# Two ticks' transposes at a time, emptied by one instruction of 1024 columns; hi and lo parts made by GpSimd

## The chip, the core and the metric

One core of a Trainium2 chip runs the kernel. The engines run their own programs in order and meet through semaphores: TensorE (PE, its weight loads PEld), VectorE (DVE), ScalarE (ACT), GpSimd (POOL) and SyncE (SP), which here issues the DMAs. The metric is the device time of the core in microseconds.

## The reference

A graph attention block: layer norm and ReLU, 16 heads of width 32, an adjacency matrix added twice to the scores, and a residual sum. B = 8 batches, N = 1024 rows, D = 512.

```python
h = jnp.maximum(_layernorm(x, axis=-1), 0.0)
q, k, v = (split_heads(h @ W.T) for W in (Wq, Wk, Wv))
a = jnp.einsum('bhnd,bhmd->bhnm', q, k) * D ** (-0.5) + (adj + adj)[:, None]
a = jnp.where(jnp.any(a != 0, axis=-1, keepdims=True), a, -jnp.inf)
p = jnp.where(jnp.isnan(softmax(a)), 0.0, softmax(a))
o = jnp.einsum('bhnm,bhmd->bhnd', p, v)
x = x + merge_heads(o) @ Wo.T
```

## The kernel before

**Tiles and ticks.** The 16 heads go in four groups g = 0 to 3 of J = 4 heads, and a batch's work in 256 ticks, 64 to a group and 8 to a tile of 128 rows (t = 0 to 7). Batch 0 and batch 7 are written out, batches 1 to 6 are a loop; the program of every engine runs over the same ticks. In an even tick PE makes the scores of one head and one tile, two matmuls of 512 columns into one of two buffers in PSUM (L529). DVE adds twice adj to them in place and finds the row maximum (L810, 1024 columns). ACT takes the exponential into `probs` in the odd tick (L650).

**Transposes.** Ten ticks later (`T_LAG`) the 128x512 block mi (0 to 7) of a finished tile is transposed: in each tick four transposes of 128x128 (L494) into one of the two PSUM banks of `blockT`, by turns. One instruction of 512 columns empties a bank into one of 11 rooms of `probsT`: DVE for the blocks 1, 3 and 7 (L819), ACT for the other five (L619). A transpose waits until its own bank, filled two ticks before, has been emptied (`brought`). Once in 8 ticks PE multiplies a tile's eight blocks with v into `o_acc` (L504, 64 matmuls): a PV pass, in ticks 3, 11, 19 and so on.

**Side units.** All else that needs TensorE goes through one PSUM bank, `side`, in units that a table (`plan`) gives to ticks. hT: a transposed block of the normalised rows, for the next batch (group 3). k, q, vT: projections for the next group (or the next batch), four parts of three matmuls each (L464), one part or two in a tick. v: vT transposed back. rT, rB: the reciprocal row sums, transposed and spread. o: the output projection of the batch before (group 0, eight units of two ticks, L480). Within a tick, PE's order was scores, transposes, side part, PV pass. The first part of a unit waits until the unit before it has been retired (`side_retired`).

**Retiring.** k, q and hT are split into a rounded hi part (ACT, L575, L597, L608) and a lo part, the rest (DVE, L701, L706, which reads `side` too); after both, `side` is free. For k and q, 16 DMAs each (SP) then stack the parts from `part_hi`, `part_lo` into `k_stack` or `q_stack`, and the next split waits for these DMAs. vT and v are copied by ACT; rT, rB and o are retired by DVE (L712, L717, L721). GpSimd only finds the reciprocal deviation of the layer norm (L871, L874). ACT and DVE do what a tick holds in this order: max (DVE), eviction, exponential (ACT), smaller steps, retiring.

Three names for what follows. A *step* is two ticks, from one score pair to the next: 32 in a group, 128 in a batch. *Pair* 0 to 3 are the blocks 0 and 1, 2 and 3, 4 and 5, 6 and 7 of a tile. A *part* is one part of a side unit.

The two places that set what a transpose waits for:

```python
if mi >= 2:
    brought(pe, tile, mi - 2)
else:
    brought(pe, tile - 1, mi + 6)
```

## Time and profile before

| | us |
|---|---|
| median of 3 runs | 3057.93 (3057.47 to 3060.61) |
| the profiled execution | 3053.76 |
| its span, first to last instruction | 3051.9 |

| engine | busy, us | share of the span |
|---|---|---|
| PE | 2887.2 | 95% |
| DVE | 2072.9 | 68% |
| ACT | 2085.9 | 68% |
| POOL | 51.5 | 2% |

Busy time of PE is counted from modelled ends of pipelined matmuls, so 95% does not say that it could not do more. How long a piece of the program takes is read from the distance between two starts on PE in the timeline. The rows are those of one execution.

### The profile page before, as it was taken

The numbers are of one execution on the slowest core, as the hardware profiler recorded it, in microseconds if no ns is written. First come the engines' busy times: TensorE is split into PE (matmuls) and PEld (weight loads), VectorE is DVE, ScalarE is ACT, GpSimd is POOL, SyncE is SP. The second block draws the span as 40 slices with busy tenths as digits, with TensorE's granted clock in tenths as the row PEclk, the third lists the DMA queues.
The fourth block names the chain that finished last, engine by engine and source line by source line (L and its number), as shares of the span: only waits on it lengthen the run. The fifth ranks groups of instructions, "written<-read, shape, count | busy, mean of one in ns | idle before, by whom it ended". The sixth has DMA issues, their size and how long they took to land.

```text
span 3051.9 us, 83148 instructions
## 1 busy us (share of the span) xinstructions
PE 2887.2 (95%) x30272; PEld 2272.9 (74%) x30272; DVE 2072.9 (68%) x3781; ACT 2085.9 (68%) x3716; POOL 51.5 (2%) x132
## 2 busy tenths in 40 slices
PE   6999999999999999999899998999989999999998
PEld 4777777777677776777777777777776777777775
DVE  5667766777567775677756777567775677756774
ACT  4677756777567774777747776577765777657774
POOL 0000000000000000000000000000000000000000
PEclk8999999999999999999999999999999999999999
DMA  7333333224322243223432234322343233432221
GB/s 243 116 80 77 113 115 86 75 71 123 106 81 72 74 134 93 82 67 78 139 88 81 67 88 126 95 74 70 92 119 98 71 77 91 128 89 70 67 54 43
DMA packets 235489, 283.29 MB, mean 93 GB/s; under 512 B 38544, under 2 KB 133904, under 8 KB 234288
## 3 DMA queue, kind: packets, MB, share of 16 engines
q1 hardware_dynamic: 235056, 277.63, 32.6%
q8 instruction: 257, 4.21, 0.6%
q14 instruction: 176, 1.44, 0.2%
HBM read 120.19 MB, written 23.07 MB: 47 GB/s over the span
## 4 chain that ended last, share of the span: by engine, by line
PE 81%; issue 8%; ACT 5%; DVE 4%; SPq 1%; DMA 1%; ACTq 0%; DVEq 0%; POOL 0%; POOLq 0%
PE blockT L494 23%; PE side L464 17%; PE o_acc L504 16%; PE scores L529 15%; PE side L480 7%; ACT probs L650 3%; DVE probsT L819 2%; PE side L475 1%; PE scores L480 1%; ACT probsT L619 1%; SPq L331 1%; DVE hT_lo L706 1%; ACT part_hi L597 1%; ACT hT_hi L575 1%; ACT part_hi L608 0%
## 5 line engine op out<-in xcount | busy, mean ns | idle before, releaser
L810 DVE CUSTOM_DVE_ANT_0 scores<-scores,adj_sb 128x1024 f32<-128x1024 f32 x1024 | 1257.7, 1228 | 671.6 <-PE scores L529 666.4
L650 ACT ACTIVATE probs<-scores,neg_max 128x1024 f32<-128x1024 f32 x1024 | 1145.6, 1119 | 194.4 <-DVE neg_max L810 151.7
L494 PE MATMUL blockT<-ident,probs 128*128 128x128 f32 x8192 | 1177.7, 275 | 52.3 <-DVE probsT L819 47.5
L494 PEld LDWEIGHTS blockT<-ident,probs 128*128 128x128 f32 x8192 | 967.9, 141 | 319.2 <-DVE probsT L819 78.6
L619 ACT ACTIVATE probsT<-blockT 128x512 f32<-128x512 f32 x1280 | 757.3, 600 | 611.7 <-PE blockT L494 587.2
L529 PE MATMUL scores<-k_stack,q_stack 128*128 128x512 f32 x2048 | 736.6, 441 | 61.1 <-issue 26.8
L464 PE MATMUL side<-hT_hi,w_part 128*128 128x512 f32 x1488 | 622.9, 432 | 3.4 <-DMA w_part<-wv_split 3.4
L819 DVE COPY probsT<-blockT 128x512 f32<-128x512 f32 x768 | 525.8, 685 | 107.8 <-PE blockT L494 99.0
L504 PE MATMUL o_acc<-probsT,v_sb 128*32 128x128 f32 x16384 | 500.3, 274 | 0.0
L504 PEld LDWEIGHTS o_acc<-probsT,v_sb 128*32 128x32 f32 x16384 | 431.6, 110 | 62.3 <-issue 60.3
L529 PEld LDWEIGHTS scores<-k_stack,q_stack 128*128 128x128 f32 x2048 | 330.4, 190 | 197.7 <-issue 97.6
L464 PEld LDWEIGHTS side<-hT_hi,w_part 128*128 128x128 f32 x1488 | 283.3, 190 | 41.8 <-issue 3.6
L464 PE MATMUL side<-hT_lo,w_part 128*128 128x512 f32 x744 | 293.3, 394 | 0.0
L480 PE MATMUL side<-wo_sb,oT 128*128 128x512 f32 x448 | 214.1, 600 | 2.4 <-DVE part_lo L701 1.8
L650 ACT ACTIVATION_READ_ACCUMULATOR probs<-scores,neg_max 128x1 f32 x1024 | 207.1, 202 | 0.0
L464 PEld LDWEIGHTS side<-hT_lo,w_part 128*128 128x128 f32 x744 | 143.6, 193 | 5.7
L810 DVE DVE_READ_ACCUMULATOR2_ANT neg_max<- 128x1 f32 x1024 | 144.6, 141 | 0.0
L701 DVE SCALAR_TENSOR_TENSOR part_lo<-side,part_hi 128x512 fp32r<-128x512 f32 x124 | 85.5, 690 | 76.9 <-ACT part_hi L608 44.3
L480 PEld LDWEIGHTS side<-wo_sb,oT 128*128 128x128 f32 x448 | 76.2, 190 | 62.0 <-issue 53.6
L721 DVE TENSOR_TENSOR xbuf<-side,xbuf 128x512 f32<-128x512 f32 x56 | 38.8, 692 | 64.4 <-PE side L480 64.4
L625 ACT ACTIVATE oT<-o_acc 128x512 f32<-128x512 f32 x64 | 38.3, 599 | 33.3 <-PE o_acc L504 32.8
L871 POOL TENSOR_SCALAR var_eps<-moments 128x1 f32<-128x1 f32 x64 | 14.7, 230 | 2540.8 <-DVE moments L680 2540.7
(62 smaller groups left out, 838.2 us busy)
## 6 DMA issues: line engine op xcount, KB each, us to landing
xbuf<-in_x SPq DMA_DIRECT2D x128, 256.0 KB, 3.2
adj_sb<-in_adj SPq DMA_DIRECT2D x64, 512.0 KB, 4.2
k_stack<-part_hi SPq DMA_DIRECT2D x504, 64.0 KB, 2.0
k_stack<-part_lo SPq DMA_DIRECT2D x504, 64.0 KB, 2.0
q_stack<-part_hi SPq DMA_DIRECT2D x504, 64.0 KB, 2.0
q_stack<-part_lo SPq DMA_DIRECT2D x504, 64.0 KB, 2.0
out<-xbuf SPq DMA_DIRECT2D x64, 256.0 KB, 2.1
w_part<-wk_split SPq DMA_DIRECT2D x31, 512.0 KB, 4.4
```

What stands on the lines that cost most here:

```text
L464: last = nc.tensor.matmul(bank[:, :], weights[w], h[:, p, c * D:(c + 1) * D], start=p == 0 and i == 0, stop=p == KC - 1 and i == 2)
L480: last = nc.tensor.matmul(bank[:, :], oT[:, p, c * P:(c + 1) * P], wo_sb[:, p, :], start=p == 0, stop=p == KC - 1)
L494: last = nc.tensor.transpose(blockT[:, mi % 2, j * P:(j + 1) * P], probs[:, t % 2, j, mi * P:(mi + 1) * P], ident[:, :])
L504: last = nc.tensor.matmul(o_acc[j * HD:(j + 1) * HD, (t % 4) * P:(t % 4 + 1) * P], v_sb[:, gi % 2, mi, j * HD:(j + 1) * HD], probsT[:, roo ...
L529: mm = nc.tensor.matmul(scores[:, s % 2, c * D:(c + 1) * D], q_stack[:, j, t * P:(t + 1) * P], k_stack[:, g % 2, j, c * D:(c + 1) * D], st ...
L619: nc.scalar.activation(probsT[:, room(i), :], blockT[:, mi % 2, :], ACT.Copy).then_inc(act_brought, 1)
L625: nc.scalar.activation(oT[:, half_index // 2 % G, half_index % 2 * D:(half_index % 2 + 1) * D], o_acc[:, :], ACT.Copy).then_inc(o_brought, 1)
L650: nc.scalar.activation(probs[:, t % 2, j, :], scores[:, s % 2, :], ACT.Exp, bias=neg_max[:, g % 2, t * J + j:t * J + j + 1], scale=-1.0, a ...
L701: nc.vector.scalar_tensor_tensor(parts[1], bank[:, :], 1.0 if kind == "k" else SCALE / 2, parts[0].bitcast(F32), ALU.mult, ALU.subtract).t ...
L721: nc.vector.tensor_tensor(xbuf[:, c % 4, :], bank[:, :], xbuf[:, c % 4, :], ALU.add).then_inc(side_retired, 1)
L810: nc.vector.tensor_tensor_reduce(out=scores[:, s % 2, :], in0=scores[:, s % 2, :], in1=adj_sb[:, t, :], scale=-2.0, scalar=BIG, op0=ALU.ad ...
L819: nc.vector.tensor_copy(probsT[:, room(i), :], blockT[:, m % 2, :]).then_inc(dve_brought, 1)
```

## The change

PE: the transposes of two ticks, eight in a row, are issued in the odd tick, behind the side parts of both ticks (and ahead of the PV pass); `T_LAG` in effect is 11. They wait for the eviction of the pair before. Evictions: one instruction of 1024 columns empties both banks, ACT for the pairs 0 and 2 (ticks 3 and 7 of every eight), DVE for the pairs 1 and 3 (ticks 5 and 1). `probsT` has 10 rooms in place of 11. Splits in the loop over ticks: ACT copies `side` into a new SBUF tensor `raw` and frees the bank; GpSimd makes the hi part (a copy that rounds) and the lo part (a subtraction) from `raw`. ACT's next such copy waits until GpSimd is done with the one before; it no longer waits for the stacking DMAs, GpSimd does. SP's stacking DMAs wait for GpSimd. The table `RETIRE_AT` puts every retiring at the end of its own tick, as it was. The splits ahead of the first tick stay with ACT and DVE. GpSimd's program, a loop over tiles before, now runs over ticks.

```diff
-ROOMS = 11
-DVE_BLOCKS = (1, 3, 7)
+ROOMS = 10
+DVE_PAIRS = (1, 3)
+ACT_PAIRS = tuple(n for n in range(4) if n not in DVE_PAIRS)
+RETIRE_AT = {"ACT": {0: (0, 1), 1: (0, 1)}, "DVE": {0: (0, 1), 1: (0, 1)}}
...
+        raw = sb("raw", [P, D])
...
         def brought(eng, i_tile, mi):
-            if mi in DVE_BLOCKS:
...
+            pair = mi // 2
+            mine, done = ((DVE_PAIRS, dve_brought) if pair in DVE_PAIRS else (ACT_PAIRS, act_brought))
+            wait(eng, done, i_tile * len(mine) + mine.index(pair) + 1)
...
                 else:
-                    brought(pe, tile - 1, mi + 6)
+                    brought(pe, tile - 1, 6)
...
-                    i = tick - T_LAG
-                    if not (first and i < 0) and i < BSLOTS:
-                        transposes(b * G * T + i // 8, i // 8 % T, i % 8)
                     for s, gu, u, p, end in PLAN:
...
                         side_part(bb, gg, u, p, end, unit_index(b, first, last, gu, u))
+                    i = tick - T_LAG - 1
+                    if i % 2 == 0 and not (first and i < 0) and i < BSLOTS:
+                        transposes(b * G * T + i // 8, i // 8 % T, i % 8)
+                        transposes(b * G * T + i // 8, i // 8 % T, i % 8 + 1)
...
+            def retire(b, gu, unit, index):
+                kind, c = unit
+                act.wait_ge(side_computed, index + 1)
+                if kind in SPLIT:
+                    wait(act, raw_parted, part_index(b, gu, unit))
+                if kind == "hT":
+                    nc.scalar.activation(raw[:, :], side[:, :], ACT.Relu).then_inc(side_retired, 1)
+                elif kind == "k":
+                    nc.scalar.activation(raw[:, :], side[:, :], ACT.Copy).then_inc(side_retired, 1)
...
             def bring(b, i):
                 tile, mi = b * G * T + i // 8, i % 8
-                act.wait_ge(block_done, tile * 8 + mi + 1)
...
-                nc.scalar.activation(probsT[:, room(i), :], blockT[:, mi % 2, :], ACT.Copy).then_inc(act_brought, 1)
+                act.wait_ge(block_done, tile * 8 + mi + 2)
+                wait(act, pv_done, b * BSLOTS + before_in_room(i + 1) + 1)
+                nc.scalar.activation(probsT[:, room(i):room(i) + 2, :], blockT[:, :, :], ACT.Copy
+                                     ).then_inc(act_brought, 1)
...
-                        nc.vector.tensor_copy(probsT[:, room(i), :], blockT[:, m % 2, :]).then_inc(dve_brought, 1)
...
+                        nc.vector.tensor_copy(probsT[:, room(i):room(i) + 2, :], blockT[:, :, :]
+                                              ).then_inc(dve_brought, 1)
...
+            def split(b, g, unit, index):
+                wait_apart(pool, side_retired, index + 1)
...
+                nc.gpsimd.tensor_copy(hi, whole).then_inc(raw_rounded, 1)
+                wait_apart(pool, raw_rounded, n + 1)
+                nc.gpsimd.tensor_tensor(lo, whole, hi.bitcast(F32), ALU.subtract).then_inc(raw_parted, 1)
```

**On PE, group 1 of the first batch, ticks 16 and 17**, a step with two parts of the k unit (three matmuls each). Before:

```order
L529 MATMUL scores<-k_stack,q_stack 128x512 x2
L494 MATMUL blockT<-ident,probs 128x128 x4
L464 MATMUL side<-hT_hi,w_part 128x512
L464 MATMUL side<-hT_lo,w_part 128x512
L464 MATMUL side<-hT_hi,w_part 128x512
L494 MATMUL blockT<-ident,probs 128x128 x4
```

With the change:

```order
L549 MATMUL scores<-k_stack,q_stack 128x512 x2
L484 MATMUL side<-hT_hi,w_part 128x512
L484 MATMUL side<-hT_lo,w_part 128x512
L484 MATMUL side<-hT_hi,w_part 128x512 x2
L484 MATMUL side<-hT_lo,w_part 128x512
L484 MATMUL side<-hT_hi,w_part 128x512
L514 MATMUL blockT<-ident,probs 128x128 x8
```

The second tick's transposes came between the two parts, and the step ended with a part; now both parts follow the scores and all eight transposes end the step.

**On PE, the same group, ticks 12 to 15**: rB in tick 13 (the four matmuls with `pick`) and the first part of k in tick 15. Before:

```order
L529 MATMUL scores<-k_stack,q_stack 128x512 x2
L494 MATMUL blockT<-ident,probs 128x128 x8
L475 MATMUL side<-rT,pick 128x128 x4
L529 MATMUL scores<-k_stack,q_stack 128x512 x2
L494 MATMUL blockT<-ident,probs 128x128 x8
L464 MATMUL side<-hT_hi,w_part 128x512
```

With the change:

```order
L549 MATMUL scores<-k_stack,q_stack 128x512 x2
L495 MATMUL side<-rT,pick 128x128 x4
L514 MATMUL blockT<-ident,probs 128x128 x8
L549 MATMUL scores<-k_stack,q_stack 128x512 x2
L484 MATMUL side<-hT_hi,w_part 128x512
L484 MATMUL side<-hT_lo,w_part 128x512
```

Each side unit has moved from behind the transposes of its odd tick to ahead of them, so the transposes of a step now stand behind whatever its side part waits for.

**On DVE, the same ticks**, where the instruction that writes `oT` from `side` retires rB. Before:

```order
L819 COPY probsT<-blockT 128x512
L810 ISA scores,neg_max<-scores,adj_sb 128x1024
L810 ISA neg_max 128x1
L819 COPY probsT<-blockT 128x512
L717 TENSOR_TENSOR oT<-side,oT 128x512
```

With the change:

```order
L831 ISA scores,neg_max<-scores,adj_sb 128x1024
L831 ISA neg_max 128x1
L841 COPY probsT<-blockT 128x1024
L738 TENSOR_TENSOR oT<-side,oT 128x512
L831 ISA scores,neg_max<-scores,adj_sb 128x1024
```

The retiring still stands behind the eviction of its tick; the eviction ahead of it now has 1024 columns and belongs to transposes that PE issues after rB.

## Rows read from the trace of the kernel before

**Rows 1.** The page's busy part: busy us, share of the span, instructions.

```profile
PE 2887.2 (95%) x30272; PEld 2272.9 (74%) x30272; DVE 2072.9 (68%) x3781; ACT 2085.9 (68%) x3716; POOL 51.5 (2%) x132
```

**Rows 2.** Groups by line: busy us, mean ns of one, idle before and what ended it.

```profile
L810 DVE CUSTOM_DVE_ANT_0 scores<-scores,adj_sb 128x1024 f32<-128x1024 f32 x1024 | 1257.7, 1228 | 671.6 <-PE scores L529 666.4 <-issue 2.2
...
L650 ACT ACTIVATE probs<-scores,neg_max 128x1024 f32<-128x1024 f32 x1024 | 1145.6, 1119 | 194.4 <-DVE neg_max L810 151.7 <-PE blockT L494 35.9
...
L619 ACT ACTIVATE probsT<-blockT 128x512 f32<-128x512 f32 x1280 | 757.3, 600 | 611.7 <-PE blockT L494 587.2 <-PE o_acc L504 24.1
...
L819 DVE COPY probsT<-blockT 128x512 f32<-128x512 f32 x768 | 525.8, 685 | 107.8 <-PE blockT L494 99.0 <-PE o_acc L504 8.7
...
L701 DVE SCALAR_TENSOR_TENSOR part_lo<-side,part_hi 128x512 fp32r<-128x512 f32 x124 | 85.5, 690 | 76.9 <-ACT part_hi L608 44.3 <-ACT part_hi L597 32.6
...
L874 POOL TENSOR_TENSOR rstd<-var_eps,half 128x1 f32<-128x1 f32 x64 | 36.6, 572 | 5.3
```

**Rows 3.** Timeline without side work, group 2: start us, us, engine, instruction, idle before.

```profile
1795.96 0.73 PE L529 MATMUL scores<-k_stack,q_stack 128*128 128x512 f32 x2
...
1796.53 1.03 PE L494 MATMUL blockT<-ident,probs 128*128 128x128 f32 x8
1796.88 1.23 DVE L810 CUSTOM_DVE_ANT_0 scores<-scores,adj_sb 128x1024 f32<-128x1024 f32 x1 [1.52 <-PE scores L529]
1797.17 0.60 ACT L619 ACTIVATE probsT<-blockT 128x512 f32<-128x512 f32 x1 [1.71 <-PE blockT L494]
...
1797.32 0.72 PE L529 MATMUL scores<-k_stack,q_stack 128*128 128x512 f32 x2
...
1797.88 0.60 PE L494 MATMUL blockT<-ident,probs 128*128 128x128 f32 x4
...
1798.03 0.69 DVE L819 COPY probsT<-blockT 128x512 f32<-128x512 f32 x1
...
1798.78 0.66 PE L494 MATMUL blockT<-ident,probs 128*128 128x128 f32 x4 [0.30 <-DVE probsT L819]
...
1803.08 1.95 PE L504 MATMUL o_acc<-probsT,v_sb 128*32 128x128 f32 x64
...
1804.96 0.73 PE L529 MATMUL scores<-k_stack,q_stack 128*128 128x512 f32 x2
...
1805.53 1.03 PE L494 MATMUL blockT<-ident,probs 128*128 128x128 f32 x8
...
1806.25 0.60 ACT L619 ACTIVATE probsT<-blockT 128x512 f32<-128x512 f32 x1 [1.25 <-PE blockT L494]
```

**Rows 4.** Idle time ahead of blockT's instructions, by what ended it (us, times).

```profile
  DVE probsT L819: 126.0, 216
```

**Rows 5.** Timeline, group 2: start of a step with two side parts, and of the next.

```profile
1744.61 0.64 PE L529 MATMUL scores<-k_stack,q_stack 128*128 128x512 f32 x2
...
1747.35 0.64 PE L529 MATMUL scores<-k_stack,q_stack 128*128 128x512 f32 x2
```

**Rows 6.** Timeline, group 0: start of a step with an o unit, and of the next.

```profile
1540.10 1.03 PE L529 MATMUL scores<-k_stack,q_stack 128*128 128x512 f32 x2
...
1545.15 1.02 PE L529 MATMUL scores<-k_stack,q_stack 128*128 128x512 f32 x2
```

**Rows 7.** Groups 0, 1, 3 and a start of batch 4: us, busy (instructions), PEclk, DMA.

```profile
1525.25:1638.80 113.55, 111.72 (x987) 81.12 (x987) 65.31 (x115) 62.24 (x111) 0.00 (x0) 0.97 0.29 81
1638.80:1723.63 84.83, 81.48 (x923) 66.41 (x923) 59.81 (x109) 63.82 (x115) 0.00 (x0) 1.00 0.31 82
...
1808.47:1904.69 96.22, 85.40 (x955) 70.49 (x955) 69.36 (x130) 69.90 (x126) 3.17 (x8) 0.99 0.44 128
...
1525.25:1530.53 5.28, 5.28 (x17) 4.40 (x17) 1.98 (x3) 1.80 (x3) 0.00 (x0) 0.50 0.04 11
```

**Rows 8.** Timeline, the start of batch 4.

```profile
1526.26 1.91 PE L494 MATMUL blockT<-ident,probs 128*128 128x128 f32 x8
```

**Rows 9.** Timeline on PE, the first scores of batch 5.

```profile
1904.69 0.79 PE L529 MATMUL scores<-k_stack,q_stack 128*128 128x512 f32 x1 [6.33 <-issue]
```

More of the change, by code:

```diff
@@ L293, in units_ending, with units_due @@
             return [(g, u) for s, g, u, _, end in PLAN if s == tick and end and exists(g, u, first, last)]
+        def units_due(tick, place, first, last, engine):
+            return [gu for late in (1, 0) for gu in units_ending(tick - late, first, last)
+                    if (gu[1][0] in BY_ACT) == (engine == "ACT")
+                    and RETIRE_AT[engine][(tick - late) % 2] == (late, place)]
         @block.sync
@@ L569, in _, with retire_head @@
         def _(act):
-            def retire(b, g, unit, index, hi=part[0], head=False, bank=side[:, :]):
-                kind, c = unit
+            def retire_head(n):
+                (kind, c), bank = HEAD[n], head_bank(n)
+                hi = first_part.get(HEAD[n], part)[0]
+                act.wait_ge(side_computed, n + 1)
                 if kind == "hT":
-                    act.wait_ge(side_computed, index + 1)
                     nc.scalar.activation(hT_hi[:, :, c * P:(c + 1) * P],
@@ L608, in retire @@
                     nc.scalar.activation(hi, bank[:, :], ACT.Copy, scale=SCALE / 2).then_inc(hi_split, 1)
-            def stacked(parts, count):
-                for j in range(J):
-                    wait(act, parts[j], count * 16 * 4)
+            def retire(b, gu, unit, index):
[7 more added lines that the diff above has]
+                    nc.scalar.activation(raw[:, :], side[:, :], ACT.Copy).then_inc(side_retired, 1)
+                elif kind == "q":
+                    nc.scalar.activation(raw[:, :], side[:, :], ACT.Copy, scale=SCALE / 2).then_inc(side_retired, 1)
+                else:
+                    nc.scalar.activation(v_sb[:, fed(b, gu, unit)[1] % 2, c * 4:(c + 1) * 4, :],
+                                         side[:, :].rearrange("p (i n) -> p i n", i=4), ACT.Copy
+                                         ).then_inc(side_retired, 1)
@@ L636, in _, with sides @@
                     split_w(SPLIT_AT[n])
-                retire(0, 0, unit, n, first_part.get(unit, part)[0], head=True, bank=head_bank(n))
+                retire_head(n)
+            def sides(b, tick, place, first, last):
+                for gu, u in units_due(tick, place, first, last, "ACT"):
+                    retire(b, gu, u, unit_index(b, first, last, gu, u))
             def body(b, first, last):
@@ L641, in body @@
                     g, t, mi = tick // SLOTS, tick % SLOTS // 8, tick % 8
-                    i = tick - T_LAG
-                    if i % 8 not in DVE_BLOCKS and not (first and i < 0) and i < BSLOTS:
+                    sides(b, tick, 0, first, last)
+                    i = tick - T_LAG - 1
+                    if i % 2 == 0 and i % 8 // 2 in ACT_PAIRS and not (first and i < 0) and i < BSLOTS:
                         bring(b, i)
@@ L660, in body @@
                         bring_o(hh, (b * BSLOTS) + i + 1, o_used)
-                    for gu, u in units_ending(tick, first, last):
-                        bb, gg = fed(b, gu, u) if u[0] in ("k", "q", "vT", "v") else (b, gu)
-                        retire(bb, gg, u, unit_index(b, first, last, gu, u))
+                    sides(b, tick, 1, first, last)
             bodies(act, body, lambda: None)
@@ new lines, in _, with body @@
+            for t in range(T):
+                find_rstd(0, t)
+            def body(b, first, last):
+                for tick in range(BSLOTS):
+                    if not last:
+                        for t, slots in enumerate(NORM_AT):
+                            if slots[1] == tick:
+                                find_rstd(b + 1, t)
+                    for gu, u in units_ending(tick, first, last):
+                        if u[0] in SPLIT:
+                            split(b, gu, u, unit_index(b, first, last, gu, u))
```

128 lines of the change are left out of this document (66 added, 62 removed).

## The prediction

> **What bounds the kernel now.** I read the busy shares first: PE 95%, DVE and ACT 68% each [rows 1]. That looks like a kernel with nothing to gain away from TensorE, but the busy time of PE is modelled, so the second look is at the distance from one score pair to the next, which I call a step (two ticks). In a stretch without side work one step takes 1.36 us when nothing is waited for (1795.96 to 1797.32 in [rows 3]): a pair of score matmuls (0.57 to the first transpose) and eight transposes (the other 0.79). A PV pass adds 1.88 (3.24 in all, from the same kind of step: 1.36 + 64 matmuls, 1803.08 to 1804.96). Four steps and one pass are then 4 x 1.36 + 1.88 = 7.3 us of TensorE, and they take 9.00 (1795.96 to 1804.96). So in stretches without side work PE waits a fifth of the time, and for what is seen in the same rows: a transpose starts 0.06 us after the eviction of its bank (COPY 1798.03 + 0.69, transpose 1798.78), and 126 us of engine idle time near blockT's instructions ended with DVE's evictions [rows 4]. In steps with two side parts PE is the bound: 1744.61 to 1747.35 is 2.74 us, without a wait [rows 5]. That the kernel is at two limits by turns, TensorE where there is side work and the path transpose, eviction, next transpose where there is none, is what the change has to be judged by.
>
> **The change part by part.**
>
> *Transposes in pairs.* Before, a transpose group of one bank waited for the eviction of the same bank, issued two ticks earlier; the other bank's eviction ran beside it. Now eight transposes fill both banks, one instruction empties both, and the next eight wait for it. That is one loop per step: eight transposes (1.03, the row at 1805.53; from a standing start a little more, as four take 0.66 at 1798.78 and 0.60 at 1797.88; I take 1.04), the wake of the evicting engine, the eviction of 1024 columns, the wake of PE. The wakes: ACT began 0.64 after the start of the eight at 1796.53, that is 0.04 after its four ended at 0.60, and 0.72 after those at 1805.53, that is 0.12; I take 0.08. PE's is 0.06 [rows 3]. No eviction of 1024 columns stands in the trace. On ACT the nearest row is the exponential, 1024 columns from PSUM, 1.12, and I take that; its bounds are 1.20 (two of 600) and as far below, say 1.0, for a copy without a row sum. On DVE the bounds are 1.2 and 1.37 (two of 685), the nearest row the max of 1024 columns at 1.23; I take 1.22 [rows 2]. The loop is 1.04 + 0.08 + 1.12 + 0.06 = 2.30 us with ACT and 2.40 with DVE, 2.35 on average, since pairs alternate. Beside it PE does the score pair and any side parts of the step: 0.57 + 0.79 = 1.36 without a side part, 2.11 with one (0.75), 2.75 with two. So a step without a side part or with one goes to 2.35, a step with two stays at 2.75. In the step behind a PV pass (the pass comes behind pair 0's transposes) PE has 3.24 plus its side parts, which hides the loop.
>
> The larger instruction was meant to save fixed time on ACT and DVE: 1280 x 0.60 + 768 x 0.685 = 1294 us of evictions [rows 2] become 512 x 1.12 + 512 x 1.22 = 1198, 96 us of engine time. The Trainium skill, page Perfetto Trace Analysis, section Optimizing Scalar/DVE Operations, says that larger operations can improve throughput if the engine is saturated, and that where these engines only cause bubbles elsewhere, breaking instructions up may let work complete sooner. ACT and DVE at 68% are not saturated, so the trace puts this case under the second half; the first half is the rival Relief below.
>
> *Groups 1 and 2* (84.83 us now for group 1 [rows 7], and group 2 has the same work) have 32 steps: 20 with at most one part and no pass before (20 x 2.35 = 47.0), 4 with two parts (11.0), 8 behind a pass (8 x 3.24 = 25.9, and side work in them: three of one part, two of two, one rB of about 0.6, in all 5.6). Sum 89.5. To this comes a wait behind DVE's own max: in a step behind a pass without side work, max starts 0.92 after the scores and holds DVE for 1.15 (1796.88 to 1798.03), 2.07 in all, while the transposes end at 0.57 + 1.04 + 0.08 = 1.69; 0.4 twice, 0.8.
>
> *Side units that DVE retires.* The side part now comes ahead of the transposes of its odd tick, and DVE's program has the eviction of that tick ahead of the retiring. Where that pair is DVE's (1 and 3), the side bank comes free 1.12 + 1.22 + 0.69 = 3.0 us after the transposes began (0.69 as any DVE instruction of 512 columns [rows 2]), and the next side unit, if it stands in the next step, holds PE: queued behind it are that step's transposes. rB(1) at tick 13 ahead of k(0) at 15: 3.0 + 0.75 against 2.35, 1.4 us; rT(0) at 49 ahead of rB(0) at 51: 0.8 us. Groups 1 and 2: 89.5 + 0.8 + 2.2 = 92.5, **7.7 us more each**.
>
> *Group 0* (113.55 now, with the slow clock of its start [rows 7]). An o unit has a step of 5.05 (1540.10 to 1545.15 [rows 6]); I take 4.9, since four changes between transposes and matmuls become two. Six such steps 29.4, two behind a pass 13.6, the six others behind one 26.1, eight of two parts at 2.8 with 1.9 for the slow clock 24.3, ten at 2.35 23.5: 116.9. DVE's order costs here where an o or rB ends in ticks 5, 9, 13, 33 and 41 with a unit in the next step: 1.65 + 0.9 + 3 x 1.7 = 7.65; max 0.4. Sum 125, **11.5 more**.
>
> *Group 3* (96.22 [rows 7]; its end holds the pause between batches, 6.33 us of PE idle [rows 9], 5.8 more than a step without side work waits anyway, and I leave it as it is). 15 steps at 2.35 (35.3), nine with two parts (25), eight behind a pass (29.1), 5.8, max 0.8, rT before rB 0.8. The hT units stand in every second tick, and before, they cost PE waits for DVE's second part. Now the side bank is free after ACT's copy, but ACT's next copy waits for GpSimd's two instructions on the one raw buffer, and behind that copy ACT's evictions and exponentials queue.
>
> *GpSimd.* It has only one-column instructions in the trace, 0.57 us for a TENSOR_TENSOR; that bounds an instruction of 512 columns from below, and from above I take three times DVE's 0.69, 2.1 (an estimate). I take 1.1 each, nearer to DVE's row, 2.2 per split [rows 2]. With ACT's 0.60 and wakes that is 2.9 to 3.0 per hT against steps of 2.35: some 2 us a batch. Of 2.2 us per k or q split, nothing is on the path: the stacking DMAs (16 issues on SP) start a microsecond or so later, ahead of scores that are 18 ticks away or more. Group 3: 98.8, **2.5 more**. The Trainium skill, page GPSIMD Engine Reference, section Elementwise — side-by-side cycle accounting, gives 4497 ns for an fp32 tensor_tensor of 2048 columns; a quarter, about 1.1 us, is an estimate from that page.
>
> DVE loses 124 + 64 second parts (85.5 us of them in the row of part_lo [rows 2]). As it is not the bound where the loop is, that buys nothing by itself.
>
> *The sum.* An inner batch: 11.5 + 2 x 7.7 + 2.5 = 29.4; six of them 176. The first batch has no o units: I count 22. The last has no side work in most of group 3, eight times four steps at 3.24 + 2.80 + 2.30 + 2.40 = 10.74 instead of 9.00, 14 in place of 2.5: 41. In all 239 us on the profiled execution's 3053.76: 3293. The median of the runs is 4 us above the profiled execution, so about **3300 us**, 8% slower. The forecast's own bounds: 65 loop steps a batch, 520 in all, by -0.1 to +0.12 us for the evictions (-52, +62); DVE's order half as dear (-51); GpSimd free or at 2.1 each (-14, +90).
>
> **The rivals.** *Relief (faster).* DVE's and ACT's queues, not the wakes, set today's waits, and with the second parts gone from DVE every step falls to PE's time. Group 1 would be 32 x 1.36 + 8 x 1.88 + 20.7 of side work = 79.3, 5.5 less; with the same in the other groups 32 x 5.5 = 176, and the time **2880**. It decides only where eviction and wakes fit beside the score pair and the side parts: 2.11 - 1.04 = 1.07 us for a step with one part, 0.32 for one without; 600 or 685 ns for half the columns [rows 2] speak against it. The rule that fits here is on the same page of the Trainium skill (Optimizing Tensor Performance, Matmuls): rotate matmul groups through PSUM banks so that one eviction overlaps the next group; it speaks against this change, and by it the time is the forecast's.
>
> *GpSimd is slow.* If a split takes 4.2 us, an hT step goes to 5.0, six of them a batch at 2.1 over what I counted: 16 a batch with what queues on ACT, **3390**.
>
> *The clock falls.* After the pause between batches TensorE runs at 0.50 of full speed, its lower level of 1.2 GHz, and eight transposes take 1.91 [rows 7, 8]. If the loop's gaps of about 1 us in each step brought this on, four steps without side work would take 3 x 3.2 (1.91 in place of 1.04) and 2 x 3.24 behind the pass, 16.1 instead of 10.74; some 44 such fours make 235 us on top: **3535**. Against it: group 1 holds 1.00 with waits of a similar kind [rows 7].
>
> *Nothing to tell.* The waits saved on side units and the new ones cancel: about 3058.
>
> **How the numbers follow.** Forecast 0.70, slow GpSimd 0.12, clock 0.07, relief 0.08, nothing to tell 0.03. A measurement of this kernel tells 0.2% from no change. Faster 0.08, same 0.03, slower 0.89. The range takes the forecast's bounds, not all added at once, and slow GpSimd: 3190 to 3420; outside lie the clock, relief, the cancelling case and the forecast's tails.
>
> **What would show it.** Right: in steps without side work the transposes start 2.3 to 2.4 us apart, each just behind an eviction of 1.1 to 1.25 us; four such steps take 10.7; group 1 takes 92 to 93, group 0 about 125; DVE's and ACT's busy shares fall and PE's too; PE waits at side matmuls for DVE at ticks 6, 15, 35, 43. Wrong: evictions near 0.7 us, or side steps that carry the evictions without a gap; GpSimd instructions over 2 us with ACT waiting for them; a granted clock under 0.95 inside the groups.

## The result and the profile after

| | us |
|---|---|
| changed kernel, median of 4 runs | 3429.59 (3426.51 to 3432.14) |
| kernel before, beside it | 3057.70 (3054.83 to 3060.61) |
| ratio | 1.1216 [1.1196, 1.1235] |

The changed kernel is 12.2% slower, 372 us; forecast were 8% and 239 us. The time is 130 us above the forecast and 10 us above the end of its range. The sign and the mechanism held; the sum was too small.

The busy part of the page, the answer to [rows 1]:

```profile
PE 2976.4 (87%) x30272; PEld 2284.0 (67%) x30272; DVE 2130.1 (62%) x3345; ACT 1910.4 (56%) x2948; POOL 394.0 (12%) x492
```

No engine became the bound: every share but POOL's fell, while the time rose. So most of the loss is waiting: PE's idle time grew from 165 us (3051.9 - 2887.2) to 448 (3424.7 - 2976.4), and the rest of the difference lies in its busy time, whose ends are modelled. The groups by line (busy us, mean ns of one, idle time just before and what ended it), the answer to [rows 2]:

```profile
L514 PE MATMUL blockT<-ident,probs 128*128 128x128 f32 x8192 | 1097.1, 277 | 224.7 <-DVE probsT L841 163.6
...
L636 ACT ACTIVATE probsT<-blockT 128x1024 f32<-128x1024 f32 x512 | 524.8, 1025 | 793.3 <-PE blockT L514 770.5
L841 DVE COPY probsT<-blockT 128x1024 f32<-128x1024 f32 x512 | 626.2, 1223 | 313.7 <-PE blockT L514 313.1
...
L924 POOL TENSOR_TENSOR part_lo<-raw,part_hi 128x512 fp32r<-128x512 f32 x124 | 158.6, 1279 | 19.5 <-POOL part_hi L922 17.3
```

The evictions did get cheaper: 524.8 + 626.2 = 1151 us of engine time where 1294 stood (count times mean in both), 143 us less. That saved nothing, because both engines wait for PE's transposes (770.5 and 313.1 us) and PE for them. The waits ahead of blockT's instructions, against the 126.0 us of [rows 4]. This view adds idle time ahead of a matmul to idle time ahead of its weight load, and so counts most waits of PE twice; ahead of the matmuls alone, DVE's eviction ends 163.6 us, and 47.5 before:

```profile
  DVE probsT L841: 331.4, 361
  ACT probsT L636: 126.1, 226
  ACT probs L673: 105.6, 112
```

Four steps without side work (start us, us, engine, instruction, idle before), to be read against [rows 3]:

```profile
1913.80 0.73 PE L549 MATMUL scores<-k_stack,q_stack 128*128 128x512 f32 x2
...
1914.37 1.03 PE L514 MATMUL blockT<-ident,probs 128*128 128x128 f32 x8
1914.72 1.23 DVE L831 CUSTOM_DVE_ANT_0 scores<-scores,adj_sb 128x1024 f32<-128x1024 f32 x1 [2.73 <-PE scores L549]
...
1915.87 1.22 DVE L841 COPY probsT<-blockT 128x1024 f32<-128x1024 f32 x1
...
1917.15 1.09 PE L514 MATMUL blockT<-ident,probs 128*128 128x128 f32 x8 [1.27 <-DVE probsT L841]
...
1917.99 0.71 PE L549 MATMUL scores<-k_stack,q_stack 128*128 128x512 f32 x2
...
1918.35 1.02 ACT L636 ACTIVATE probsT<-blockT 128x1024 f32<-128x1024 f32 x1 [1.10 <-PE blockT L514]
...
1919.43 1.09 PE L514 MATMUL blockT<-ident,probs 128*128 128x128 f32 x8 [0.72 <-ACT probsT L636]
...
1920.65 1.23 DVE L841 COPY probsT<-blockT 128x1024 f32<-128x1024 f32 x1 [0.46 <-PE blockT L514]
...
1922.02 1.06 PE L514 MATMUL blockT<-ident,probs 128*128 128x128 f32 x8 [0.76 <-DVE probsT L841]
...
1923.01 1.95 PE L524 MATMUL o_acc<-probsT,v_sb 128*32 128x128 f32 x64
...
1924.90 0.73 PE L549 MATMUL scores<-k_stack,q_stack 128*128 128x512 f32 x2
...
1925.47 0.38 PE L514 MATMUL blockT<-ident,probs 128*128 128x128 f32 x2
```

Read the starts of the transposes: 1914.37, 1917.15, 1919.43, 1922.02, 1925.47. Between two of them stands one eviction and nothing overlaps it but the score pair and, in the last stretch, the PV pass. The four steps take 11.10 us (1913.80 to 1924.90), forecast 10.74, before 9.00.

Batch 4 by group (us, busy times, PEclk, DMA share, GB/s), the answer to [rows 7]:

```profile
1704.40:1832.94 128.54, 112.73 (x987) 81.00 (x987) 67.53 (x103) 56.31 (x87) 7.54 (x8) 0.98 0.26 72
1832.94:1929.09 96.15, 84.82 (x925) 66.34 (x924) 62.88 (x97) 58.32 (x90) 7.56 (x8) 1.00 0.28 73
1929.09:2025.34 96.25, 84.86 (x926) 66.32 (x924) 67.02 (x109) 58.33 (x90) 10.73 (x16) 1.00 0.24 62
2025.34:2127.57 102.23, 87.02 (x957) 70.30 (x956) 66.91 (x110) 65.00 (x101) 26.18 (x32) 0.99 0.42 120
```

Forecast were 125, 92.5, 92.5 and 98.8. Every group is 3.4 to 3.8 us over, at a granted clock of 0.98 to 1.00 (0.97 to 1.00 in [rows 7]): the miss of this batch is spread evenly over its groups.

### The profile page after: what moved, and what is told of

Its sections match the earlier page's. It is cut to its first block, busy times and chain, and to the rows that moved or that the text cites. A ratio compares the mean times of both kernels' runs of the same rounds, so it can differ in the third digit from the quotient of the medians.

```text
span 3424.7 us, 80402 instructions
## 1 busy us (share of the span) xinstructions
PE 2976.4 (87%) x30272; PEld 2284.0 (67%) x30272; DVE 2130.1 (62%) x3345; ACT 1910.4 (56%) x2948; POOL 394.0 (12%) x492
## 3 DMA queue, kind: packets, MB, share of 16 engines
q14 instruction: 156, 1.28, 0.1%
## 4 chain that ended last, share of the span: by engine, by line
PE 73%; DVE 11%; issue 8%; ACT 4%; SPq 2%; POOL 1%; DMA 1%; DVEq 1%; ACTq 0%; POOLq 0%
PE blockT L514 26%; PE side L484 14%; PE o_acc L524 14%; PE scores L549 10%; DVE probsT L841 7%; PE side L500 6%; ACT probsT L636 2%; SPq L348 1%; PE side L495 1%; PE scores L500 1%; ACT probs L673 1%; DVE scores L831 1%; POOL hT_lo L924 1%; DVE xbuf L742 1%; DVE rinv_parts L774 1%
## 5 line engine op out<-in xcount | busy, mean ns | idle before, releaser
L831 DVE CUSTOM_DVE_ANT_0 scores<-scores,adj_sb 128x1024 f32<-128x1024 f32 x1024 | 1255.9, 1227 | 891.5 <-PE scores L549 889.1
L514 PE MATMUL blockT<-ident,probs 128*128 128x128 f32 x8192 | 1097.1, 277 | 224.7 <-DVE probsT L841 163.6
L514 PEld LDWEIGHTS blockT<-ident,probs 128*128 128x128 f32 x8192 | 924.4, 142 | 480.3 <-DVE probsT L841 167.7
L636 ACT ACTIVATE probsT<-blockT 128x1024 f32<-128x1024 f32 x512 | 524.8, 1025 | 793.3 <-PE blockT L514 770.5
L841 DVE COPY probsT<-blockT 128x1024 f32<-128x1024 f32 x512 | 626.2, 1223 | 313.7 <-PE blockT L514 313.1
L484 PE MATMUL side<-hT_hi,w_part 128*128 128x512 f32 x1488 | 558.5, 403 | 73.3 <-DVE oT L738 35.9
L549 PEld LDWEIGHTS scores<-k_stack,q_stack 128*128 128x128 f32 x2048 | 311.3, 192 | 120.5 <-issue 81.3
L922 POOL CAST part_hi<-raw 128x512 fp32r<-128x512 f32 x124 | 76.0, 613 | 2457.5 <-ACT raw L626 1541.0
L924 POOL TENSOR_TENSOR part_lo<-raw,part_hi 128x512 fp32r<-128x512 f32 x124 | 158.6, 1279 | 19.5 <-POOL part_hi L922 17.3
L628 ACT ACTIVATE v_sb<-side 128x512 f32<-128x512 f32 x124 | 74.6, 602 | 50.3 <-PE side L484 47.5
L924 POOL TENSOR_TENSOR hT_lo<-raw,hT_hi 128x512 fp32r<-128x512 f32 x56 | 71.5, 1277 | 9.3 <-POOL hT_hi L922 8.6
```

Source lines behind the costliest of these rows:

```text
L484: last = nc.tensor.matmul(bank[:, :], weights[w], h[:, p, c * D:(c + 1) * D], start=p == 0 and i == 0, stop=p == KC - 1 and i == 2)
L514: last = nc.tensor.transpose(blockT[:, mi % 2, j * P:(j + 1) * P], probs[:, t % 2, j, mi * P:(mi + 1) * P], ident[:, :])
L549: mm = nc.tensor.matmul(scores[:, s % 2, c * D:(c + 1) * D], q_stack[:, j, t * P:(t + 1) * P], k_stack[:, g % 2, j, c * D:(c + 1) * D], st ...
L628: nc.scalar.activation(v_sb[:, fed(b, gu, unit)[1] % 2, c * 4:(c + 1) * 4, :], side[:, :].rearrange("p (i n) -> p i n", i=4), ACT.Copy).th ...
L636: nc.scalar.activation(probsT[:, room(i):room(i) + 2, :], blockT[:, :, :], ACT.Copy).then_inc(act_brought, 1)
L831: nc.vector.tensor_tensor_reduce(out=scores[:, s % 2, :], in0=scores[:, s % 2, :], in1=adj_sb[:, t, :], scale=-2.0, scalar=BIG, op0=ALU.ad ...
```

## The experiments: parts of the change taken back

Ratios are to the kernel before, run on the same chip, with a 95% interval.

**two_evictions**: the changed kernel, but each bank emptied by its own instruction, as soon as its own four transposes are done, and each bank's next four wait for that one alone.

```diff
-            wait(eng, done, i_tile * len(mine) + mine.index(pair) + 1)
+            wait(eng, done, (i_tile * len(mine) + mine.index(pair)) * 2 + mi % 2 + 1)
...
-                act.wait_ge(block_done, tile * 8 + mi + 2)
-                wait(act, pv_done, b * BSLOTS + before_in_room(i + 1) + 1)
-                nc.scalar.activation(probsT[:, room(i):room(i) + 2, :], blockT[:, :, :], ACT.Copy
-                                     ).then_inc(act_brought, 1)
+                for n in range(2):
+                    act.wait_ge(block_done, tile * 8 + mi + n + 1)
...
+                    nc.scalar.activation(probsT[:, room(i + n), :], blockT[:, n, :], ACT.Copy
+                                         ).then_inc(act_brought, 1)
```

> The changed kernel with one edit: each bank of a pair is emptied by its own instruction of 512 columns, both on the pair's engine, and the transposes of a bank wait for that bank alone. Pairs, side parts ahead of transposes and GpSimd's parts stay. Theory (the single instruction for both banks closes a loop of transposes, eviction, transposes): on ACT the first bank is empty 0.60 + 0.12 + 0.60 = 1.3 us after the first transpose starts and the second at 1.9, so the loop shrinks from 2.28 to 2.59 us to about 1.5 to 1.7; four steps without side work go from 11.10 to between 8.5 and 9.3 us, group 1 from 96.2 to 86 to 89, the whole to about 3190 (3120 to 3260). Rival (side parts ahead of the transposes together with DVE's order, or GpSimd, carry the loss): four steps stay above 10.5 and the time above 3370.

Measured: 3206.93 us, 1.0486 [1.0468, 1.0503]. 223 of the 372 us are gone. In the timeline of this kernel, a place without side work:

```profile
1887.36 1.20 ACT L637 ACTIVATE probsT<-blockT 128x512 f32<-128x512 f32 x2
...
1887.60 0.71 PE L549 MATMUL scores<-k_stack,q_stack 128*128 128x512 f32 x2
...
1888.14 1.12 PE L514 MATMUL blockT<-ident,probs 128*128 128x128 f32 x8
```

ACT is busy with the two banks until 1888.56, and the next transposes start at 1888.14: bank 0 is refilled while bank 1 is emptied. That overlap is what the single instruction removes.

**two_evictions_same_loop**: again two instructions of 512 columns, but both start after all eight transposes, and the next eight wait for both. It tells the size of the instruction from the loop of waits.

```diff
-                    brought(pe, tile, mi - 2)
+                    brought(pe, tile, mi - 2 | 1)
...
+                for n in range(2):
+                    act.wait_ge(block_done, tile * 8 + mi + 2)
...
+                    nc.scalar.activation(probsT[:, room(i + n), :], blockT[:, n, :], ACT.Copy
+                                         ).then_inc(act_brought, 1)
```

> The changed kernel with one edit: two instructions of 512 columns in place of one of 1024, but they start only when all eight transposes are done, and the next transposes wait for the second. Theory (the loss is the loop of waits, not the size of the instruction): the loop is as long as before the edit or longer, 1.09 + 0.11 + 0.60 + 0.50 + 0.06 = 2.36 us with ACT (2.28 now) and about 2.65 with DVE (2.59 now); the whole 3430 to 3490. Rival (the instruction of 1024 columns does the harm, by holding its engine's queue): like the run with two evictions that are waited for bank by bank, 3200 to 3280.

Measured: 3458.53 us, 1.1307 [1.1288, 1.1325].

```profile
2034.14 1.08 ACT L637 ACTIVATE probsT<-blockT 128x512 f32<-128x512 f32 x2 [1.17 <-PE blockT L514]
...
2035.28 1.09 PE L514 MATMUL blockT<-ident,probs 128*128 128x128 f32 x8 [0.79 <-ACT probsT L637]
```

The same 512-column instructions as in two_evictions, and 252 us more. So it is the loop and not the size. The size is worth a little: two take 1.08 us on ACT where one takes 1.025, and this kernel is 29 us slower than the changed one.

**dve_retires_first**: the changed kernel with DVE's retiring ahead of its eviction in odd ticks.

```diff
-RETIRE_AT = {"ACT": {0: (0, 1), 1: (0, 1)}, "DVE": {0: (0, 1), 1: (0, 1)}}
+RETIRE_AT = {"ACT": {0: (0, 1), 1: (0, 1)}, "DVE": {0: (0, 1), 1: (0, 0)}}
```

> The changed kernel with one number of its table changed: in odd ticks DVE retires rT, rB and o ahead of the eviction of that tick. Theory (a side unit that ends in an odd tick of a DVE pair is held until the eviction behind it is done): the steps behind it lose 1.5 to 2.5 us each, five in group 0, two in the other groups; some 14 us a batch, 100 us in all: 3325 (3290 to 3370). In group 1, ticks 14 and 15 go from 3.84 to about 2.5. Rival (the side bank's waits come from elsewhere, GpSimd or the reciprocal chain): less than 25 us of change.

Measured: 3328.75 us, 1.0889 [1.0871, 1.0907], 101 us less than with the change. The place that the prediction priced at 1.4 us, rB(1) ahead of k(0) in group 1. The changed kernel:

```profile
1853.37 1.09 PE L514 MATMUL blockT<-ident,probs 128*128 128x128 f32 x8
...
1854.21 0.71 PE L549 MATMUL scores<-k_stack,q_stack 128*128 128x512 f32 x2
...
1854.58 1.23 DVE L841 COPY probsT<-blockT 128x1024 f32<-128x1024 f32 x1 [0.26 <-PE blockT L514]
...
1855.73 0.68 DVE L738 TENSOR_TENSOR oT<-side,oT 128x512 f32<-128x512 f32 x1
...
1856.46 0.50 PE L484 MATMUL side<-hT_hi,w_part 128*128 128x512 f32 x1 [1.54 <-DVE oT L738]
```

With DVE retiring first:

```profile
1797.02 0.68 DVE L738 TENSOR_TENSOR oT<-side,oT 128x512 f32<-128x512 f32 x1
1797.05 0.71 PE L549 MATMUL scores<-k_stack,q_stack 128*128 128x512 f32 x2
...
1797.62 1.21 DVE L841 COPY probsT<-blockT 128x1024 f32<-128x1024 f32 x1
1797.76 0.19 PEld L484 LDWEIGHTS side<-hT_hi,w_part 128*128 128x128 f32 x1 [0.44 <-DVE oT L738]
```

In the first, PE's transposes are behind a side matmul, the matmul behind the retiring, the retiring behind an eviction of other transposes. In the first the side matmul's weights come 2.25 us after the scores began (1854.21 to 1856.46), in the second 0.71 (1797.05 to 1797.76).

**splits_by_act_dve**: the changed kernel with the parts made by ACT and DVE again, as before.

```diff
-                            stack_k((gu + 1) % 2, u[1], raw_parted, part_index(b, gu, u) + 1)
+                            stack_k((gu + 1) % 2, u[1], side_retired, index + 1)
...
-                    nc.scalar.activation(raw[:, :], side[:, :], ACT.Copy).then_inc(side_retired, 1)
+                    nc.scalar.activation(part_hi[:, :], side[:, :], ACT.Copy).then_inc(hi_split, 1)
...
-                        if u[0] in SPLIT:
-                            split(b, gu, u, unit_index(b, first, last, gu, u))
+                        pass
```

> The changed kernel with GpSimd's part undone: ACT makes the hi parts and DVE the lo parts from the side bank, as before the change; pairs, the eviction of 1024 columns and the order on TensorE stay. Theory (GpSimd costs through its own 1.9 us per split where hT units follow one another, and through DVE's instructions of 16 columns that took up to 1.26 us in place of 0.17 beside it, which rT waits for): these instructions return to 0.17, the 92 us of idle time ahead of rT's matmul shrink to under 15, and the whole falls by 20 to 80 us, less what DVE's 180 lo parts cost behind max and eviction: 3340 to 3430. Rival A (GpSimd is the main cause): under 3250. Rival B (GpSimd's parts were a gain that the loop covers): above 3440.

Measured: 3426.11 us, 1.1215 [1.1196, 1.1235], the changed kernel's time. Losses and gains cancel, and the largest that the steps show (numbered from 0 in each group of batch 4) are these. Step 17 of group 1 takes 5.31 us in place of 4.38, as DVE's second part is back ahead of an eviction. PE's waits for DVE ahead of rT's matmuls fall from 38.3 to 18.4 us; they were expected to vanish all but a few, so about half of them come from DVE's own queue. And step 15 of group 3 goes from 3.96 to 2.99 us, as PE no longer waits for GpSimd's last hT_lo, which it does in the changed kernel:

```profile
2072.40 0.51 PE L484 MATMUL side<-hT_hi,w_part 128*128 128x512 f32 x1 [1.65 <-POOL hT_lo L924]
```

**after_rinv_early**: the changed kernel with DVE's reciprocal row sums, five small instructions ahead of rT, two ticks earlier.

```diff
-                        step = tick - (s - INVERT_STEPS - 1)
+                        step = tick - (s - INVERT_STEPS - 3)
```

> The changed kernel with one edit: DVE makes the reciprocal row sums (the short steps ahead of rT) two ticks earlier. Theory: PE really stands at rT for DVE, because these steps are queued on DVE behind evictions of 1024 columns and beside GpSimd's subtractions; in the changed kernel's trace 92 us of PE's idle time end with these steps. Two ticks earlier they are done in time, and most of the 92 us that is not the loop's own wait goes: about 3390 us (3350 to 3410). Rival: the wait at rT only takes the place of the loop's wait behind it, and the time stays at 3420 to 3435 us.

Measured: 3395.42 us, 1.1106 [1.1087, 1.1124], 34 us less than with the change. The row of rT's transposes, of the changed kernel:

```profile
L492 PE MATMUL side<-ident,rinv_parts 128*32 128x128 f32 x64 | 17.9, 279 | 56.4 <-DVE rinv_parts L778 38.3 <-DVE xbuf L742 11.7 <-ACT v_sb L628 6.3
```

and with the early steps:

```profile
L492 PE MATMUL side<-ident,rinv_parts 128*32 128x128 f32 x64 | 17.5, 273 | 17.5 <-DVE xbuf L742 11.1 <-ACT v_sb L628 6.4
```

L778, the last of the five, no longer ends any wait. The 92 us of the expectation are 38.3 ahead of the matmuls and 53.8 ahead of their weight loads, for the most part the same waits on two tracks, so PE had lost 38.3. Of the 34 us that come back, distances between score pairs put 20 in group 0 and 3 each in groups 1 and 2, where most of the 10.6 and 11.6 us of these waits lay beside the loop's own.

## The experiments: pairs of transposes without the loop

**two_evictions_dve_first** puts two_evictions and dve_retires_first together (both diffs above).

> The changed kernel with both edits that helped: each bank emptied by its own instruction and waited for alone (3207 alone), and DVE's retiring ahead of its eviction in odd ticks (3329 alone, 101 less than 3430). Theory (the two waits are separate): what the second edit saves shrinks a little, since the evictions ahead of a retiring then start earlier: 1.3 to 1.7 us in five steps of group 0, 1.4 and 0.8 in groups 1 and 2: 80 to 95 us, the whole 3110 to 3130. Rival (they are the same wait): 3180 or more.

Measured: 3139.86 us, 1.0267 [1.0250, 1.0284], a little above what was expected: behind two_evictions DVE's order is worth 67 us, not 101, presumably since an eviction of one bank ahead of the retiring is shorter.

**both_engines**: as the last, and in every pair ACT empties bank 0 while DVE empties bank 1.

```diff
-            pair = mi // 2
-            mine, done = ((DVE_PAIRS, dve_brought) if pair in DVE_PAIRS else (ACT_PAIRS, act_brought))
-            wait(eng, done, i_tile * len(mine) + mine.index(pair) + 1)
+            wait(eng, (act_brought, dve_brought)[mi % 2], i_tile * 4 + mi // 2 + 1)
...
+                nc.scalar.activation(probsT[:, room(i), :], blockT[:, 0, :], ACT.Copy).then_inc(act_brought, 1)
...
+                        nc.vector.tensor_copy(probsT[:, room(i + 1), :], blockT[:, 1, :]).then_inc(dve_brought, 1)
```

> A version meant to beat both: the changed kernel with ACT emptying the first bank of every pair and DVE the second, 512 columns each, side by side; transposes wait for their own bank; DVE retires ahead of its eviction. Theory: the loop of a bank is 0.60 + 0.12 + 0.60 or 0.69 + 0.06 = 1.4 to 1.5 us, little over TensorE's 1.36 for a step without side work; DVE's queue (max 1.15, eviction 0.61) and ACT's (eviction 0.5, exponential 1.1) need 1.6 to 1.76 a step. Four steps without side work 7.6 to 8.4 (9.00 before the change), group 1 79 to 83, the whole 2960 to 3040. Rival (the side parts ahead of the transposes cost as such): group 1 above 86 and the whole above 3080.

Measured: 3067.88 us, 1.0029 [1.0016, 1.0041]; the expected gain over the kernel before did not come. Its group 1 takes 83.9 us, less than the 84.83 of [rows 7], but PE waits 44.3 us for the reciprocal steps ahead of rT's matmuls (87 with the waits ahead of their weight loads).

**both_engines_rinv_early**: the same with these steps two ticks earlier.

> Transposes of two ticks together, bank 0 emptied by ACT and bank 1 by DVE, with DVE retiring ahead of its eviction, and now with the reciprocal steps of DVE two ticks earlier. Theory: what kept that kernel at the time of the kernel before were some 87 us of waits at rT for these steps; with half of them gone about 3025 us (3000 to 3050). Rival: the waits are taken by the evictions behind them, and the time stays at 3060 to 3075 us.

Measured: 3037.71 us, 0.9933 [0.9917, 0.9950]. The waits at rT for DVE are gone, 30 us come back, and the kernel is 0.7% faster than before.

## The experiments: GpSimd without the pairs

**gpsimd_alone**: the kernel before, with the parts made by GpSimd (and 10 rooms), transposes and evictions as they were.

```diff
-                    nc.scalar.activation(part_hi[:, :], side[:, :], ACT.Copy).then_inc(hi_split, 1)
+                    nc.scalar.activation(raw[:, :], side[:, :], ACT.Copy).then_inc(side_retired, 1)
...
+                nc.gpsimd.tensor_copy(hi, whole).then_inc(raw_rounded, 1)
+                wait_apart(pool, raw_rounded, n + 1)
+                nc.gpsimd.tensor_tensor(lo, whole, hi.bitcast(F32), ALU.subtract).then_inc(raw_parted, 1)
```

> The kernel before with GpSimd's part alone: ACT copies the side bank to raw, GpSimd makes both parts, SP and TensorE wait for it; transposes each tick, one bank per eviction of 512 columns and the order of before stay; probsT has 10 rooms in place of 11. Theory (the loss lies in the pairs and their one eviction): within 1.5% of before, 3040 to 3100, with DVE's 16-column instructions up to 1.2 us beside GpSimd and the side bank free earlier. Rival (GpSimd carries a large part of the loss): above 3200.

Measured: 3032.32 us, 0.9916 [0.9899, 0.9932], faster than expected and than the kernel before. Why is seen in step 17 of group 1. Timeline of the kernel before:

```profile
1684.69 0.69 DVE L701 SCALAR_TENSOR_TENSOR part_lo<-side,part_hi 128x512 fp32r<-128x512 f32 x1 [0.54 <-ACT part_hi L597]
1685.30 0.68 DVE L819 COPY probsT<-blockT 128x512 f32<-128x512 f32 x1
...
1686.04 0.66 PE L494 MATMUL blockT<-ident,probs 128*128 128x128 f32 x4 [0.90 <-DVE probsT L819]
```

With GpSimd alone:

```profile
1672.52 0.60 ACT L624 ACTIVATE raw<-side 128x512 f32<-128x512 f32 x1
...
1672.96 0.69 DVE L840 COPY probsT<-blockT 128x512 f32<-128x512 f32 x1 [0.20 <-PE blockT L515]
...
1673.14 1.23 PE L515 MATMUL blockT<-ident,probs 128*128 128x128 f32 x8
```

Before, DVE's program had the second part ahead of the eviction, and the second part waited for ACT's first: the eviction came at 1685.30, and PE stood 0.90 us. Without it the eviction starts 0.20 us after DVE's last work, and PE's eight transposes run through. The step goes from 5.21 to 4.28 us.

**gpsimd_alone_four_dve** gives DVE, which now has room, four blocks of eight in place of three.

```diff
-DVE_BLOCKS = (1, 3, 7)
+DVE_BLOCKS = (1, 3, 5, 7)
```

> The kernel before with GpSimd's part alone (3032 in its own run), and DVE emptying four blocks of eight (1, 3, 5, 7) in place of three. Theory (GpSimd's part took 130 us of lo parts from DVE and made room there, while ACT's evictions behind its exponentials are what transposes wait for): steps without side work get shorter by 0.1 to 0.3 us each, the whole 2990 to 3025. Rival (DVE's max is the next bound there): 3030 to 3060.

Measured: 3029.99 us, 0.9903 [0.9887, 0.9920], as gpsimd_alone: the expected gain did not come. What steps 20, 24 and 28 of group 1 won (0.34, 0.49 and 0.33 us) was for the most part lost in steps 25 (0.32) and 4 (0.43), and in step 4 a row stands out:

```profile
1637.54 1.28 POOL L922 TENSOR_TENSOR part_lo<-raw,part_hi 128x512 fp32r<-128x512 f32 x1 [0.18 <-POOL part_hi L920]
...
1637.88 0.98 DVE L775 CAST rinv_parts<-rinv_parts 128x16 fp32r<-128x16 f32 x1
...
1638.77 0.68 DVE L840 COPY probsT<-blockT 128x512 f32<-128x512 f32 x1
```

A cast of 16 columns, 0.17 us elsewhere, takes 0.98 and ends with GpSimd's subtraction; the eviction stands behind it, and PE waited 0.98 us for that.

**gpsimd_four_rinv_early** moves these steps two ticks ahead (the diff of after_rinv_early), out of the subtraction's way.

> The kernel before with the parts made by GpSimd and four blocks of eight evicted by DVE, and now with the reciprocal steps of DVE two ticks earlier. Theory: these 16-column steps ran beside GpSimd's subtraction, were stretched from 0.17 us to as much as 1 us by it, and held rT and DVE's evictions behind them; earlier they are out of its way: about 3005 us (2990 to 3025). Rival: the steps were hidden by other waits and the time stays at 3025 to 3035 us.

Measured: 3011.72 us, 0.9850 [0.9833, 0.9866]: 1.5% faster than the kernel before, the best kernel here. The cast is back at a mean of 170 ns, and step 4 of group 1 goes from 2.68 to 1.97 us.

**before_rinv_early** is the control: the kernel before with that edit alone.

> The kernel before with one edit: DVE's reciprocal row sums two ticks earlier. It is the control for the gain of that edit beside GpSimd's subtractions. Theory: in the trace of the kernel before no idle time of PE at rT ends with these steps and each takes 0.17 us, so that moving them changes nothing: 3050 to 3064 us. Rival: the old place is poor for itself, and the gain of 18 us comes here too: about 3040 us.

Measured: 3057.87 us, 1.0002 [0.9993, 1.0011]. The edit is worth nothing by itself; it pays only beside GpSimd's subtractions, or where DVE's queue is long.

## Why the prediction came out as it did

**Where the 372 us went.** Undone one after another: the overlap of the banks' evictions 223 us (3429.6 to 3206.9), DVE's order 67 (3139.9), both engines on one pair 72 (3067.9), the reciprocal steps 30 (3037.7): 392 in all, as the last of these kernels is 20 us below the kernel before. What is left of the pairs is small: both_engines_rinv_early and gpsimd_four_rinv_early differ in transposing by pairs and in what goes with that, and ran beside each other: 3037.7 against 3011.7, 26 us.

**The loop: right in kind, too small in size.** "2.30 us with ACT and 2.40 with DVE" measured 2.28 and 2.59. ACT's is 1.09 + 0.11 + 1.02 + 0.06: the copy was cheaper than the exponential that was taken for it, and the transposes and ACT's wake as much dearer, so that this sum came out is partly luck. DVE's is 1.09 + 0.13 + 1.23 + 0.14. The eviction was right (1.22); the transposes and both wakes were not, and they make 0.18 of the 0.19. The wake of 0.14 stands ahead of a tile's first transposes; behind DVE's other eviction, at 1917.15, it is 0.06. The loop behind DVE's max was 2.78 (forecast 2.80).

**The step behind a PV pass: the term that failed most.** "PE has 3.24 plus its side parts, which hides the loop" measured 3.45. The loop was hidden; the price was wrong. The 3.24 took 0.79 us from the transposes to the pass, which is the time from transposes to a score pair ([rows 3], 1796.53 to 1797.32). Into a PV pass it took longer in the kernel before, too, with no wait of PE ahead of the transposes:

```profile
1802.11 1.04 PE L494 MATMUL blockT<-ident,probs 128*128 128x128 f32 x8
```

The pass begins at 1803.08 [rows 3], 0.97 us later, which is also the median of the 62 passes that follow eight transposes in that way in this trace. In the changed kernel 0.99 us pass (1922.02 to 1923.01), with a wait ahead of the transposes. So 0.18 of the missing 0.21 us lie in the passage from transposes to the pass, which the old trace held, and only 0.02 are left for the start from a wait; ahead of a score pair such a start costs 0.05 (0.84 from 1917.15 to 1917.99). Why the passage is longer, no run shows. This term's 0.21 and the 0.19 of DVE's loop, less 0.02 each for ACT's loop and the max, are the 0.36 by which the four steps are over 10.74. The kernel has 256 passes; 0.36 for each is 92 us, an estimate. Steps 8 to 11 of group 1, with side work, take 12.14 where the terms give 11.84, 0.30 more.

**The wait at rT: not foreseen.** Queued behind DVE's larger evictions were not only the retirings but the five small reciprocal steps, and rT stands on PE ahead of transposes. The prediction named the queue and looked only at its end, so its sum held nothing for this wait. By after_rinv_early it is 34 us. With the 92 it makes 126 of the 133 us that were missing, as far as the two can be added.

**DVE's order: right.** The terms (7.65 in group 0, 2.2 each in groups 1 and 2, 0.8 in group 3, with less at the ends) come to some 95 us in the whole kernel; dve_retires_first gave back 101. The step with k(0) in group 1 took 3.84 us, forecast 3.75 (2.35 + 1.4), before 2.13. The steps with ticks 6, 15, 35 and 43 of group 0, where PE was to wait for DVE, are 1.5 to 2.1 us longer in batch 4 than in dve_retires_first.

**GpSimd: right in duration, wrong in sign.** 0.61 for the copy, 1.28 for the subtraction and 0.18 between them are 2.07 us for a split, forecast 2.2. The estimate from the Trainium skill, page GPSIMD Engine Reference, section Elementwise — side-by-side cycle accounting, was 1.1 us for the subtraction; the row says 1.28, and the row decides. What failed here is "As it is not the bound where the loop is, that buys nothing by itself": in the kernel before, part_lo stood ahead of an eviction for which PE waited, and taking it away saves 0.93 us in that step; with all its other effects gpsimd_alone gains 27 us. DVE was 68% busy and still late at that place. In the changed kernel GpSimd's part comes to nothing (splits_by_act_dve): such gains are paid back at rT and behind the hT units. Behind these, steps 8 and 15 of group 3 are 0.53 and 0.97 us longer than in splits_by_act_dve, 1.5 us a batch where "some 2 us" were forecast; part of it is a wait of PE itself for hT_lo, which the prediction had not named.

**Rivals.** Relief asked for evictions near 0.7 us or hidden ones: they take 1.03 and 1.22, with 0.72 to 1.27 us of PE's idle time before the next transposes. Slow GpSimd asked for 4.2 us a split: 2.07. The falling clock asked for a granted clock below 0.95 inside the groups: it is 0.98 to 1.00, so gaps of about 1 us in every step did not bring it down here.

**The range** was built from the eviction's price, DVE's order and GpSimd. Its bounds held nothing for the passage into a PV pass (0.18 us, 256 times, some 46 us, an estimate), for the wakes of DVE's loop, or for the waits at rT.

The rule that the prediction took from the Trainium skill, page Perfetto Trace Analysis, section Optimizing Tensor Performance, to rotate matmul groups through PSUM banks so that an eviction overlaps the next group, is borne out by two kernels that differ in that alone: 3206.9 us with it, 3458.5 without.

## What to carry to other kernels

Two PSUM banks are worth having only while one is filled as the other is emptied (3206.9 us against 3458.5 here); an instruction that empties both, or a wait for both, makes one loop of them, however cheap the instruction is. Price each passage of PE from one kind of work to another with a row of that very passage: from eight transposes to a score pair it took 0.79 us here, to a PV pass 0.97. Count a wait once, where it stands ahead of a matmul and of its weight load. And look at everything that stands in the evicting engine's queue, down to the instructions of 16 columns, for who waits for it. An engine at two thirds of its time can still be late in one place, and moving one instruction out of the way of an eviction there is worth more than making all evictions larger.

## What was not expected of the hardware

DVE's smallest instructions grow beside GpSimd. In the changed kernel:

```profile
1843.77 1.27 POOL L924 TENSOR_TENSOR part_lo<-raw,part_hi 128x512 fp32r<-128x512 f32 x1 [0.18 <-POOL part_hi L922]
1843.85 1.22 DVE L774 TENSOR_TENSOR rinv_parts<-rinv_parts,keep 128x16 f32<-128x16 f32 x1
...
1846.33 0.18 DVE L778 TENSOR_TENSOR rinv_parts<-rinv_parts 128x16 fp32r<-128x16 f32 x1
...
1846.57 0.28 PE L492 MATMUL side<-ident,rinv_parts 128*32 128x128 f32 x1 [1.01 <-DVE rinv_parts L778]
```

A product of 16 columns takes 1.22 us and ends at 1845.07, 0.03 after GpSimd's subtraction; the same kind of instruction takes 0.18 us at 1846.33, with GpSimd idle. The mean of L774 is 396 ns in this kernel and 168 in the one before; in splits_by_act_dve, where GpSimd makes no parts, it is 169, and none of the 64 takes over 177. DVE's large instructions, which read PSUM, show nothing of it (max 1227 ns in this kernel and 1228 before), nor does GpSimd's (1.27 here, 1.28 on average). The Trainium skill, page SBUF — State Buffer, section SBUF: two separate sides, says that DVE and GpSimd share a pair of ports as an exclusive lock, for which a DVE instruction with two SBUF inputs waits in full while a GpSimd instruction that reads SBUF holds it; these rows agree, with a wait that ends where the subtraction ends. That the lock is the cause was not tried by itself; that GpSimd's work beside them stretches these instructions is shown by splits_by_act_dve, and that their place is what costs, by the 18 us that gpsimd_four_rinv_early gains where before_rinv_early gains none.
